# Weights loaded in eight parts over eight steps, and three changes of order, in a gated cross-attention and feed-forward kernel

**Profile.** How to read it: one execution, slowest core, us unless ns; L and a number is a source line. 1 busy time by engine, 2 the same in 40 slices (tenths; PEclk the granted TensorE clock), 3 DMA queues, 4 the chain that set the end, 5 groups by cost and what they waited for, 6 DMA issues and landing times.

```text
span 191.2 us, 4210 instructions
## 1 busy us (share of the span) xinstructions
PE 163.0 (85%) x1457; PEld 91.4 (48%) x1459; DVE 161.2 (84%) x364; ACT 138.5 (72%) x245; POOL 98.7 (52%) x204
## 2 busy tenths in 40 slices
PE   3888688897988996989889897879999799999980
PEld 3735334443443443445534432226665566566560
DVE  7899997999999998999999999999397847537544
ACT  1869246786997887888787878665986877677640
POOL 4359988888879898889894325328002000000000
PEclk9999958999999999999999999999999999999999
DMA  3999937349767667375373863503250332300303
GB/s 109 217 345 350 112 70 148 68 93 137 138 117 121 132 132 98 74 101 108 68 111 76 98 115 58 111 3 59 51 95 18 110 69 45 108 0 10 105 0 110
DMA packets 59061, 19.55 MB, mean 102 GB/s; under 512 B 53536, under 2 KB 58784, under 8 KB 59040
## 3 DMA queue, kind: packets, MB, share of 16 engines
q1 hardware_dynamic: 57280, 19.01, 49.9%
q10 hardware_dynamic: 1760, 0.27, 1.0%
HBM read 4.86 MB, written 2.10 MB: 36 GB/s over the span
## 4 chain that ended last, share of the span: by engine, by line
PE 31%; DVE 27%; issue 11%; DMA 9%; ACT 8%; POOL 7%; SPq 4%; POOLq 1%; ACTq 0%; DVEq 0%
DVE NM L743 9%; PE PO L967 8%; DMA CTX<-in_ctx 5%; PE PT L954 5%; ACT P L561 4%; PE PT L1024 4%; DMA QT<-MT 4%; PE PSA L1007 3%; DVE X L738 3%; DVE HP L724 3%; DVE YS L730 3%; PE PSB L1024 2%; PE PX L975 2%; DVE ST L680 2%; ACT OS L565 2%
## 5 line engine op out<-in xcount | busy, mean ns | idle before, releaser
L561 ACT ACTIVATE P<-PT 128x512 f32<-128x512 f32 x128 | 69.8, 596 | 20.7 <-PE PT L954 19.5
L954 PE MATMUL PT<-QT,KTA 64*128 64x512 f16 x128 | 42.8, 393 | 10.3 <-ACT P L561 6.1
L743 DVE TENSOR_REDUCE NM<-PSA 128x4 f32<-128x512 f32 x64 | 42.9, 671 | 0.0
L743 DVE TENSOR_REDUCE NM<-PSB 128x4 f32<-128x512 f32 x64 | 40.7, 669 | 0.2 <-PE PSB L940 0.2
L724 DVE TENSOR_TENSOR HP<-HF,HP 128x512 f16<-128x512 f32 x32 | 22.4, 706 | 17.9 <-ACT HP L533 17.9
L967 PE MATMUL PO<-P,VA 128*32 128x512 f32 x256 | 35.0, 618 | 2.2 <-ACT OS L565 2.2
L954 PEld LDWEIGHTS PT<-QT,KTA 64*128 64x128 bf16 x128 | 11.9, 95 | 37.1 <-ACT P L561 16.2
L940 PE MATMUL PSA<-KTA,QT 64*128 64x128 bf16 x256 | 25.4, 223 | 1.1 <-DVE NM L743 1.1
L940 PE MATMUL PSB<-KTA,QT 64*128 64x128 bf16 x256 | 25.3, 222 | 0.3 <-DVE NM L743 0.3
L320 POOL TENSOR_TENSOR QS<-Q,QS 128x768 f16<-128x768 f32 x14 | 23.0, 1641 | 0.1
L1024 PE MATMUL PT<-DT,HP 128*128 128x256 f16 x128 | 16.5, 273 | 1.8 <-DVE HP L724 1.6
(11 more groups left out here) (109 smaller groups left out, 254.4 us busy)
## 6 DMA issues: line engine op xcount, KB each, us to landing
out<-X SPq DMA_DIRECT2D x8, 256.0 KB, 2.1
X<-in_x SPq DMA_DIRECT2D x3, 512.0 KB, 10.5
UW<-in_L_ffn_up_weight SPq DMA_DIRECT2D x1, 1024.0 KB, 10.9
DW<-in_L_ffn_down_weight SPq DMA_DIRECT2D x1, 1024.0 KB, 9.8
QT<-MT SPq DMA_DIRECT2D x32, 8.0 KB
QT<-QS SPq DMA_TRANSPOSE x28, 3.2
X<-in_x SPq DMA_DIRECT2D x1, 384.0 KB, 4.7
CTX<-in_ctx SPq DMA_DIRECT2D x1, 384.0 KB, 9.5
```

Source lines behind the costliest of these rows:

```text
L561: nc.scalar.activation(P[t % 2][:, c, :], PT_[c % 2][:, :], ACT.Exp, scale=SCALE).then_inc(exp_done, 1)
L743: nc.vector.tensor_reduce(NM[b % 2][:, c // 4, c % 2, c // 2 % 2, :], PSU[u % 4].rearrange("p (g t) -> p g t", g=G), AX.X, ALU.max, negate ...
L954: nc.tensor.matmul(PT_[c % 2][:, :], KTA[rows, b, c // 2 * 128:c // 2 * 128 + 128], QT[b % 4][rows, c // 2, :], start=True, stop=True).the ...
```

**Timings so far.**

| what | value |
|---|---|
| median of 3 runs | 193.25 us (192.8 to 193.4) |
| the profiled execution | 192.99 us, its span 191.2 us |
| busy | PE 163.0 us (85%), DVE 161.2 (84%), ACT 138.5 (72%), POOL 98.7 (52%) |
| DMA rate from 7 to 15 us | up to 350 GB/s |
| issue of the up weights, 1024 KB | 5.38 us, landing 10.9 us later |
| first shifts issued, first shifted product starts | 16.34 us, 21.76 us |
| sums of one half batch, 8 matmuls, in the steady stretch | 1.06 us |
| GpSimd addition of 128x128 fp32 | 523 ns |

**Computes.**

```python
x = x + tanh(g_xattn[0]) * attention(layernorm(x), ctx_512, ctx_512)
# attention: scores = q k^T / sqrt(8); softmax over keys; times v
# feed-forward: relu(layernorm(x) @ sign(up_w).T * up_scale)
#               @ sign(down_w).T * down_scale * output_scale
x = x + tanh(g_ffn[0]) * feed_forward(layernorm(x))
```

**Modification.** The two weights (1024 KB each) are no longer loaded whole at the start, but in four parts of 256 KB each, up weights at the end of steps 0 to 3 of the sync queue, down weights at the end of steps 4 to 7; each quarter of the signs waits for its own part. The last 512 KB of tokens are loaded behind the first stacks. On ScalarE the high part of the later keys goes behind the first job of batch 1 (`layer_norm(1, 1)`, `high_queries(1)`), on GpSimd the first `shift_halves` ahead of the remainders of the keys. On VectorE the output factors of the feed-forward stage go ahead of the statistics of the third group. `up` waits for the low half of the tokens only at its fifth matmul. The last but one addition of the output goes from VectorE to GpSimd, and VectorE's last two products follow each other.

```diff
@@ -139,7 +139,7 @@
         ld_x = [sem(f"ld_x{i}") for i in range(NG + 1)]
         ld_small = sem("ld_small")
         ld_g = sem("ld_g")
-        ld_w = [sem(f"ld_w{i}") for i in range(2)]
+        ld_w = [[sem(f"ld_w{i}{q}") for q in range(4)] for i in range(2)]
         ident = sem("ident")
         zeroed = sem("zeroed")
         k_hi, k_r1, k_mid, k_lo, k_twice = (sem(n) for n in ("k_hi", "k_r1", "k_mid", "k_lo", "k_twice"))
@@ -170,7 +170,7 @@
         xt_ld = [sem(f"xt_ld{i}") for i in range(2)]
         up_done, hf_ready, hh_ready, hl_ready, down_done, y_done = (
             sem(n) for n in ("up_done", "hf_ready", "hh_ready", "hl_ready", "down_done", "y_done"))
-        ys_ready, y_ready, stored = sem("ys_ready"), sem("y_ready"), sem("stored")
+        ys_ready, y_ready, y_last, stored = sem("ys_ready"), sem("y_ready"), sem("y_last"), sem("stored")
 
         block = es.enter_context(nc.Block())
 
@@ -214,10 +214,16 @@
             load_tokens(1)
             load_context(1)
             load_tokens(2)
-            sp.dma_start(UW[:, :, :], up_w.rearrange("(k p) f -> p k f", p=128)).then_inc(ld_w[0], 16)
-            for n in range(3, NG + 1):
-                load_tokens(n)
-            sp.dma_start(DW[:, :, :], down_w.rearrange("(c p) h -> p c h", p=128)).then_inc(ld_w[1], 16)
+            load_tokens(3)
+
+            def load_up(q):
+                ks = slice(2 * q, 2 * q + 2)
+                sp.dma_start(UW[:, ks, :], up_w.rearrange("(k p) f -> p k f", p=128)[:, ks, :]).then_inc(ld_w[0][q], 16)
+
+            def load_down(q):
+                hs = slice(q % 2 * HID // 2, q % 2 * HID // 2 + HID // 2)
+                sp.dma_start(DW[:, q // 2, hs],
+                             down_w.rearrange("(c p) h -> p c h", p=128)[:, q // 2, hs]).then_inc(ld_w[1][q], 16)
 
             def stacked(b, r):
 
@@ -275,6 +281,7 @@
                 if t == -1:
                     stacked(2, 0)
                     stacked(2, 1)
+                    load_tokens(4)
                 elif has(t, 3):
                     stacked(t + 3, 1)
                 if t == B - 3:
@@ -283,6 +290,10 @@
                     down_signs(1)
                 if t in (0, 2, 3, 4, 5, 6):
                     keys(2 if t == 0 else t + 1)
+                if 0 <= t < 4:
+                    load_up(t)
+                if 4 <= t < 8:
+                    load_down(t - 4)
 
             for n in range(2):
                 for p in range(2):
@@ -292,7 +303,10 @@
                     for p in range(2):
                         tokens(n + 2, p)
                 for h in range(2):
-                    sp.wait_ge(y_ready, 2 * n + h + 1)
+                    if (n, h) == (NG - 1, 0):
+                        sp.wait_ge(y_last, 1)
+                    else:
+                        sp.wait_ge(y_ready, 2 * n + (h if n < NG - 1 else 0) + 1)
                     bs = slice(n * GB + 2 * h, n * GB + 2 * h + 2)
                     sp.dma_start(out[bs, :, :].rearrange("b s f -> s b f"), X[:, bs, :]).then_inc(stored, 16)
             sp.wait_ge(stored, 16 * 2 * NG)
@@ -402,9 +416,8 @@
             nc.gpsimd.memset(va[1][:, :, :, 0:16], 0.0).then_inc(v_ready, 1)
             nc.gpsimd.memset(va[1][:, :, :, 17 + D:32], 0.0).then_inc(v_ready, 1)
             inverse_roots(1)
-            pool.wait_ge(nb_ready, 2)
+            shift_halves(0, 0)
             rest_of_keys()
-            shift_halves(0, 0)
             low_queries(2)
             low_keys()
             shift_halves(0, 1)
@@ -432,6 +445,9 @@
             add_attention(B - 2)
             add_attention(B - 1)
             root_group(3)
+            pool.wait_ge(ys_ready, 2 * NG - 1)
+            bs = slice(B - GB, B - GB + 2)
+            nc.gpsimd.tensor_tensor(X[:, bs, :], X[:, bs, :], YS[:, 0:2, :], ALU.add).then_inc(y_last, 1)
 
 
         @block.scalar
@@ -483,7 +499,7 @@
 
             def sign(n, quarter):
 
-                act.wait_ge(ld_w[n], 16)
+                act.wait_ge(ld_w[n][quarter], 16)
                 w = slice(quarter * HK * E // 4, (quarter + 1) * HK * E // 4)
                 nc.scalar.activation(WS[n][:, w], WF[n][:, w], ACT.Sign).then_inc(sign_done, 1)
 
@@ -543,9 +559,9 @@
             act.wait_ge(qtr_done, 2)
             nc.scalar.copy(QT[0][:, 2:4, :].rearrange("p a n -> p (a n)"),
                            QBANK[1][:, 0:1024]).then_inc(qt_ready[1], 1)
-            high_keys()
             layer_norm(1, 1)
             high_queries(1, slice(0, QH))
+            high_keys()
             layer_norm(2, 1)
             high_queries(2, slice(0, QH))
             middle()
@@ -842,11 +858,11 @@
                                 norm_batch(b)
                             aggregate_group(1)
                         if c == 5:
+                            largest_everywhere()
+                            output_factors()
                             for b in range(2 * GB, 3 * GB):
                                 norm_batch(b)
                             aggregate_group(2)
-                            largest_everywhere()
-                            output_factors()
                             offsets_group(1)
                             for i in range(GB):
                                 apply_batch(1, i)
@@ -883,7 +899,7 @@
                     low_group(3)
             for h in range(2):
                 outputs(NG - 1, h)
-                add_outputs(NG - 1, h)
+            add_outputs(NG - 1, 1)
 
 
         @block.tensor
@@ -989,9 +1005,6 @@
             def up(g):
 
                 n, k = g // HK, g % HK
-                if k == 0:
-                    for p in range(2):
-                        pe.wait_ge(xt_ld[p], 16 * (n + 1))
                 if g == 0 or g == 4:
                     pe.wait_ge(ut_ld[g // 4], 16)
                 if g < 2:
@@ -1003,6 +1016,8 @@
                 else:
                     pe.wait_ge(hh_ready, g - 3)
                 for p in range(2):
+                    if k == 0:
+                        pe.wait_ge(xt_ld[p], 16 * (n + 1))
                     for c in range(FC):
                         last = nc.tensor.matmul(UB[up_bank(g)], UT[:, k, c, :], XT[n % 2][:, p, :, c, :],
                                                 start=(p == 0 and c == 0), stop=(p == 1 and c == FC - 1))
```

**After the run.** New time over old: 1.0262, so slower.

| | before | after |
|---|---|---|
| median of 4 runs | 193.32 us (192.8 to 194.55) | 199.33 us (197.04 to 201.48) |
| ratio | | 1.0262, interval 1.0158 to 1.0366 |
| profiled execution, its span | 192.99 us, 191.2 us | 201.48 us, 199.7 us |
| TensorE waiting for QT<-MT, matmuls alone | 4.1 us | 8.2 us |

The change makes the kernel slower by 2.6%, about 5.1 us (0.0262 x 193.3).

A forecast was written before the change was run, and what follows sets the result against it. Bounds: a chain through GpSimd to about 33 us, then VectorE's maxima to 113 us. 193.25 + 0.4 (head) + 1.2 (middle) - 0.2 (end) = 194.65 us; predicted 194.6 us, range 191.6 to 196.8.

The forecast's parts named there:

- the size of the loss in the attention steps: Middle, eight steps with a 256 KB load each: issue and part of the transfer delay shifts at two places, +1.2 us.
- The price of one place: Middle, shifts behind a 256 KB load: about 0.4 us issue plus part of 0.75 us transfer, 0.6 us together.
- The head: Kernel start: shift halves go first, the remainders of the keys start later, GpSimd runs some 0.4 us later; +0.4 us.
- The end: Last additions: VectorE is spared one addition of 0.69 us, GpSimd takes about 1.1 us for it; -0.2 us.
- The way to a faster kernel: Near 24 us: earlier shifts keep TensorE fed, its clock stays, loads hidden; about 191.7 us; chance of faster 0.34.

**Why the prediction was wrong.**

The direction was right, and so was the place: slower, by the parts of the weights that reach the DMA engines just ahead of the shifts. The kernel took 199.33 us where 194.6 us was predicted, outside the range up to 196.8.

- **The step that failed is the size of the loss in the attention steps.** It was put at +1.2 us: 0.6 us at each of two places where small copies (the shifts, 8 KB) leave behind a part of the weights (256 KB), 0.4 us of it for the issue of the part and the rest for some of its transfer. With the weights loaded in eight parts in the steps and nothing else changed, the time was 1.0207 of before (interval 1.0074 to 1.0340), which is +4.0 us (0.0207 x 193.3). That is the main cause of the measured outcome: 256 KB in flight when the shifts need the DMA engines. In the traces TensorE's wait for the shifts grew at three places, not two, after the change from 1.31, 0.74 and 1.29 us to 2.82, 1.48 and 1.95 us, 2.9 us in all. Seven attention steps took 3.0 us more with that change alone (48.23 us, 45.25 before). A fourth wait, of 1.94 us, is not due to the parts alone: with the weights whole at the start it is 1.46 us.
- **The price of one place was too low, by the issue everywhere and by the transfer at one place.** The issue took 0.58 us instead of 0.4. The transfer was priced from the peak rate, by which 256 KB at 350 GB/s are 0.75 us, of which 0.2 us were put down; but the parts move among transposes, and they landed 3.6 to 3.7 us after their issue (medians), while all DMAs of the core together moved 173 GB/s in the stretch read. At the first of the three places the shifts left 0.64 us behind the part and landed after 4.54 us instead of 3.66; these two delays are the 1.5 us by which that wait grew. At the other two they landed 3.21 and 3.49 us after their issue, and the 0.63 us by which they left later is nearly all of the growth of 0.7 us.
- **The bytes are needed and enough, but how much of the loss is issue is open.** A load of 1 KB at the same eight places of the sync queue left the time where it was, 1.0028 (0.9978 to 1.0078); the shifts behind it, though, landed within 1.8 us at the place read, so the issue isn't shown to be free when the bytes come with it. From ScalarE's queue, where nothing stands ahead of the shifts on their own queue, the parts cost as much, 1.0283 (1.0180 to 1.0387), and loads of 1 KB there nothing, 1.0030 (0.9976 to 1.0084). Issued right behind the shifts on the sync queue, the same parts cost nothing that can be measured, 1.0027 (0.9978 to 1.0075).
- **A second loss on top was not in the sum.** In the profiled execution after the change TensorE's clock falls to half behind waits of 1.94 and 2.82 us (granted 0.50 from 40 to 43 us, 0.56 from 53 to 56), and the seven steps are 6.3 us longer than before. With the weights in parts and nothing else changed it stayed full behind a wait of 2.81 us in the steps, and fell to half (0.52) only at 131 us, behind a wait of 2.10 us at the start of the feed-forward stage. It fits the wide spread of the times after the change, 197.0 to 201.5 us, but the runs don't prove that link.
- **The head, +0.4 us, is not settled.** With the weights back at the start all the other changes of order together had the ratio 1.0089 (1.0050 to 1.0129), 1.7 us; the prediction had +0.4 and -0.2 for them. But all 25 runs of the kernel before beside it had a median of 194.93 us, and this kernel 194.74, so a cost is not shown. In the traces about 0.4 us more lie behind the attention steps: from the fifteenth copy of the sums to the end of the span it is 70.5 us before and 70.9 us in that kernel. Whether any lie ahead of them the profile can't show: its first transposes are slow (1.03 us for eight, 0.62 before), as they are with the weights in parts and the old head. The orders of the head were not run alone.
- **The end, -0.2 us, has the wrong sign.** From VectorE's last low half to the end it is 6.7 us before and 6.8 after, in one trace each. The addition given to GpSimd took 1.26 us, close to the 1.1 us foreseen, but VectorE's addition beside it went from 0.69 to 1.26 us, and ended 0.56 us behind GpSimd's. That was left out: here VectorE's addition was held up while GpSimd added.
- **The way to a faster kernel did not come.** It needed TensorE's clock to hold near 24 us; the sums there took 1.94 us in both profiles.

**What to carry to other kernels.**

When a bulk load is moved into a pipelined loop, look for the small transfer that the loop waits for, and place the load right behind it: here that took the ratio from 1.0207 to 1.0027. A second queue did not help, because the bytes met the small transfer in the DMA engines all the same. Price a load there by its time from issue to landing inside the loop (3.6 to 3.7 us here, against 0.75 us by the peak rate), and take the delay of the small transfer, issue included, as the cost. Before one addition of a pair goes to GpSimd, price the pair as running side by side.

**What the hardware showed beside it.**

TensorE's first transposes of the stacked queries took 0.62 us for eight in some profiled executions and 1.04 us in others, at a granted clock that the profile gives as 1.00 either way. The kernel with only the load change undone has the same program as the kernel before up to there, and still shows the longer form. The timeline of the kernel before:

```profile
7.58 0.62 PE L918 MATMUL PSB<-IDH,QS 128*128 128x128 f16 x8 [0.30 <-DVE QS L621]
```

The timeline of the kernel with the weights whole at the start and the other orders changed:

```profile
8.37 1.03 PE L923 MATMUL PSB<-IDH,QS 128*128 128x128 f16 x8 [0.67 <-DVE QS L626]
```

In the second, ScalarE's last small load took 1.69 us to issue instead of 0.71, and the first copy of the sums starts at 35.48 us instead of 33.53. The eight traces fall into two groups: four have the shorter form and their first copy at 33.5 to 34.2 us, four the longer form and their first copy at 35.4 to 35.7. What makes the difference was not tried. So some 2 us of the distance between two single traces can be there before the change acts.

The other surprise: with 1 KB loads ahead of the shifts on the sync queue, the trace lists no TensorE matmul that waits for shifts, where the kernel before has 4.1 us of such waits, and the seven steps take 43.61 us instead of 45.25. The times don't resolve a gain (1.0028), and why the shifts land sooner was not tried.
